# D times x in the main loop's state sums: a product with a diagonal matrix on TensorE in place of an instruction of VectorE

**Profiler page.** The page is one execution under the profiler, slowest core; times in us unless marked ns, Lnnn a source line. Parts: engine busy times, 40 slices in busy tenths (PEclk is TensorE's granted clock), DMA queues, the critical chain, the costliest instruction groups (busy, mean ns, idle before and its releaser), DMA issues. The chain is left out here.

```text
span 1377.8 us, 19808 instructions
## 1 busy us (share of the span) xinstructions
PE 1158.5 (84%) x6200; PEld 380.4 (28%) x6201; DVE 1166.0 (85%) x2119; ACT 1048.3 (76%) x1357; POOL 114.7 (8%) x117
## 2 busy tenths in 40 slices
PE   5577588999999969999999999999999976726991
PEld 2233111222222211111111111111111116616991
DVE  7988488999999989999999999999999975933441
ACT  5668488999999979999999999999999970101320
POOL 0011410000000000000000000000000001135034
PEclk9789555555555579999999999999999998757995
DMA  5488792211121046777867577776667509003223
GB/s 171 135 269 268 279 224 54 46 26 45 47 46 32 16 125 153 171 162 174 206 159 182 133 170 184 177 183 146 155 152 173 118 21 301 3 19 96 67 86 99
DMA packets 91867, 181.60 MB, mean 132 GB/s; under 512 B 17952, under 2 KB 50272, under 8 KB 88416
## 3 DMA queue, kind: packets, MB, share of 16 engines
q1 hardware_dynamic: 85568, 174.17, 49.4%
q0 software_dynamic: 2048, 4.20, 1.0%
q10 hardware_dynamic: 4160, 2.10, 0.6%
HBM read 136.91 MB, written 43.52 MB: 131 GB/s over the span
## 5 line engine op out<-in xcount | busy, mean ns | idle before, releaser
L948 ACT ACTIVATE main_prob<-main_score 128x1024 f32<-128x1024 f32 x512 | 490.4, 1041 | 27.2 <-PE main_score L963 27.2
L795 DVE CUSTOM_DVE_ANT_0 max_over<-max_second,max_over 128x512 f32<-128x512 f32 x512 | 313.1, 706 | 19.9 <-ACT max_over L789 19.9
L789 ACT ACTIVATE max_over<-max_gap 128x512 f32<-128x512 f32 x512 | 305.3, 598 | 32.2 <-PE max_second L777 25.2
L963 PE MATMUL main_score<-q_stack,k_stack 96*128 96x512 bf16 x1024 | 289.0, 385 | 45.6 <-ACT main_prob L948 32.1
L776 PE MATMUL max_gap<-k_max,q_max 32*128 32x512 bf16 x512 | 296.0, 581 | 27.1 <-PEq L223 15.5
L777 PE MATMUL max_second<-k_max,q_max 32*128 32x512 bf16 x512 | 307.5, 603 | 0.0
L1011 DVE TENSOR_TENSOR_SCAN main_state<-main_decay,main_state 128x1024 f32<-128x1024 f32 x128 | 292.6, 2286 | 15.4 <-ACT main_decay L940 13.4
L976 PE MATMUL main_head_out<-main_prob,main_v_cols 128*32 128x512 f32 x2048 | 273.5, 606 | 1.3 <-ACT main_prob L948 0.6
L963 PEld LDWEIGHTS main_score<-q_stack,k_stack 96*128 96x128 bf16 x1024 | 68.8, 97 | 384.4 <-ACT main_prob L948 288.7
L1026 DVE TENSOR_TENSOR main_state<-main_state,scan_c_rows 128x1024 f32<-128x1024 f32 x128 | 155.7, 1216 | 0.0
L1020 DVE TENSOR_TENSOR main_state<-scan_u,scan_b_rows 128x1024 f32<-128x1024 f32 x128 | 153.4, 1198 | 0.0
(11 more groups left out here) (153 smaller groups left out, 864.6 us busy)
## 6 DMA issues: line engine op xcount, KB each, us to landing
scan_dt<-dt SPq DMA_DIRECT2D x64, 512.0 KB, 5.2
scan_u<-u SPq DMA_DIRECT2D x64, 512.0 KB, 6.7
k_stack<-k_parts SPq DMA_DIRECT2D x48, 192.0 KB
q_stack<-q_parts SPq DMA_DIRECT2D x16, 576.0 KB
q_max<-q_parts SPq DMA_DIRECT2D x32, 256.0 KB
zgate<-proj_zg SPq DMA_DIRECT2D x8, 512.0 KB, 4.8
xconv<-proj_xc SPq DMA_DIRECT2D x8, 512.0 KB, 5.2
dt<-proj_dt SPq DMA_DIRECT2D x8, 512.0 KB, 4.5
```

Source lines behind the costliest of these rows:

```text
L789: act.activation(over[n % BUFFERS][:], gap[n % BUFFERS][:], ACT.Relu).then_inc(gap_cut, 1)
L795: dve.tensor_tensor_reduce(out=over[n % BUFFERS][:], in0=second[n % BUFFERS][:], in1=over[n % BUFFERS][:], op0=ALU.add, op1=ALU.max, scale ...
L948: act.activation(prob[step % PROBS][:, x % 2 * 2:x % 2 * 2 + 2, :], score[x % 2][:], ACT.Exp, scale=SCALE).then_inc(exp_done, 1)
L963: mm = pe.matmul(score[x % 2][:, k, :], k_stack[g][:, h * SEQ + m * P:h * SEQ + (m + 1) * P], q_stack[g][:, h * SEQ + c * HALF:h * SEQ + ( ...
```

**Starting point.**

- time, median of 3: 1379.94 us (1379.74 to 1379.99)
- the profiled execution's own time: 1379.5 us
- its span, first to last instruction: 1377.8 us
- VectorE busy: 1166.0 us (85%)
- TensorE busy (matmul): 1158.5 us (84%)
- ScalarE busy: 1048.3 us (76%)
- first and last pair sum start: 510.0 us, 1130.2 us
- TensorE's granted clock, 600 to 700 us: 1.00

**Reference program.**

```python
def step(h, inp):
    dt_t, B_t, C_t, x_t = inp
    dA = jnp.exp(dt_t[:, :, None] * A[None])
    h = dA * h + (dt_t * x_t)[:, :, None] * B_t[:, None, :]
    y_t = jnp.sum(h * C_t[:, None, :], axis=-1)
    return (h, y_t)
_, ys = lax.scan(step, h0, (...))
y = ys.swapaxes(0, 1)
y = y + x_conv * D_param
y = y * jax.nn.silu(z_branch)
return y @ W_out
```

**Modification.** A matrix `d_diag` with D on its diagonal is made for each of the four channel groups at the start of the main loop. The first pair sum of each sub-block is preceded by a product of it with x, which starts the accumulation in `scan_out`; the pair sums all add to it. The gate is one instruction that reads `scan_out`. TensorE waits for the gate of the sub-block before (`y_done`) where it waited for `d_added`.

```diff
-        with_d = sb("with_d", [P, HALF])
+        d_diag = sb("d_diag", [P, SUBS, P])
...
-        d_added, y_done = sem("d_added"), sem("y_done")
+        d_ready, y_done = sem("d_ready"), sem("y_done")
...
                 s, r = y // (TPSUB // 2), y % (TPSUB // 2)
                 pe.wait_ge(hc_done, 2 * y + 2)
-                if r == 0 and s:
-                    pe.wait_ge(d_added, s)
+                if r == 0:
+                    if s:
+                        pe.wait_ge(y_done, s)
+                    else:
+                        pe.wait_ge(d_ready, SUBS)
+                    pe.wait_ge(gate_loaded[s % 2], 64 * (s // 2 + 1))
+                    pe.matmul(scan_out[:], d_diag[:, s % SUBS, :], xc[s % 2][:], start=True, stop=False)
...
-                                       start=r == 0, stop=r == TPSUB // 2 - 1)
+                                       start=False, stop=r == TPSUB // 2 - 1)
...
-                q = s % SUBS
-                dve.scalar_tensor_tensor(with_d[:], xc[s % 2][:], d_cols[:, q:q + 1], scan_out[:], ALU.mult, ALU.add).then_inc(d_added, 1)
-                dve.wait_ge(d_added, s + 1)
-                dve.tensor_tensor(y_gated[:, s, :], with_d[:], zg[s % 2][:], ALU.mult).then_inc(y_done, 1)
+                dve.tensor_tensor(y_gated[:, s, :], scan_out[:], zg[s % 2][:], ALU.mult).then_inc(y_done, 1)
...
             dve.wait_ge(d_loaded, 32)
+            for q in range(SUBS):
+                dve.tensor_scalar(d_diag[:, q, :], ident[:], d_cols[:, q:q + 1], None, ALU.mult).then_inc(d_ready, 1)
             times_b(0)
```

**Effect.** New time over old: 1.0102, so slower.

The changed kernel takes 1394.63 us (median of 5, 1392.52 to 1396.08) against 1379.74 us before (median of 5, 1378.49 to 1379.99): 14.9 us more, a ratio of 1.0102 with a 95% interval of 1.0091 to 1.0113. The prediction was 1398 us, in a range of 1393 to 1405 us.

What follows compares the result with a forecast made beforehand. ScalarE and TensorE together were taken to pace the main loop. To 1379.74 us, 16 products at 1.15 us add 18.4 us; VectorE's freed 11.9 us returns nothing, and last gate and setup about cancel: 1398 us, range 1393 to 1405 us.

Steps and rivals of the forecast that it cites:

- ScalarE and TensorE pace the loop, and VectorE does not: Main loop: ScalarE waits 64 times for TensorE, 25.9 us; VectorE waits 28 times for ScalarE's decay, 12.4 us.
- ScalarE never wait for VectorE: Main loop: all 64 of ScalarE's waits, 25.9 us, are for TensorE, none for VectorE.
- the freed VectorE time is worth nothing in the loop: Main loop: 741 ns off VectorE in each of 16 sub-blocks, about 11.9 us, becomes longer VectorE waits, not time.
- The 0.7 us that the prediction expected back at the last gate: End of the main loop: the last gate, without VectorE's removed instruction, gives back about 0.7 us.
- The four setup products: Start of the loop: four small products with the identity take about as much as the last gate returns, about 0.7 us.
- the place in front of the pair sum passes the whole product on to ScalarE: Before each sub-block's first pair sum: another 1.1 us delays the exponential by 1.1 us, and nothing behind gives it back.
- the price of one product: TensorE, each of 16 added products: two passes of 0.55 us, 1.1 us, or 1.15 us with weights and form change.
- The 0.05 us for the larger weights and the change of form: TensorE, at each added product: some 0.05 us for larger weights and the change of tile form, within the 1.15 us.

**Why the direction was right and the size 3 us too large.**

**The main cause of the outcome** is that TensorE's 16 added products each make ScalarE wait for its scores: 0.87 us more per product, 13.9 us in all, and the main loop is 14.0 us longer (646.4 against 632.4 us from the first to the last exponential) of the 14.9 us between the medians. With the product kept and VectorE's instruction put back the kernel took 1393.57 us, as slow as the changed one; with the product alone taken out it took 1381.16 us, against 1380.11 us for the kernel before; with each product given twice 1407.16 us.

**That ScalarE and TensorE pace the loop, and VectorE does not**, was predicted from the waits of the kernel before: ScalarE waited 25.9 us for TensorE and never for VectorE, while VectorE waited for ScalarE's decay. That held. VectorE was busy 613.7 of 634 us in the loop, ScalarE 606.8 and TensorE 594.4, so by busy time VectorE looks the tightest. Yet with its 11.9 us gone and no product added, the loop took 632.3 us instead of 632.4 us. What decided here was who waited for whom. The prediction also had ScalarE never wait for VectorE; it does so once in the changed kernel, for 0.4 us at the start of the loop.

**That the freed VectorE time is worth nothing in the loop** held as well: put back beside the product, the 11.9 us left the loop at 646.5 against 646.4 us, and VectorE's waits for the decay fell from 28.9 to 17.1 us. The 0.7 us that the prediction expected back at the last gate did not come. That gate does end 0.7 us sooner after the last exponential, but VectorE's wait before the next stage grew from 1.41 to 2.50 us, and the stage starts 0.3 to 0.4 us later; the cause of that is open. The four setup products, priced at about 0.7 us, took VectorE 1.4 us and made ScalarE wait 0.4 us.

**That the place in front of the pair sum passes the whole product on to ScalarE** held: the wait there went from 0.40 to 1.27 us, and to 2.12 us with two products. Moved six exponentials on, to where TensorE waited 0.21 us in the changed kernel, the product cost 9.6 us instead of 14.0 us in the loop.

**The step that missed is the price of one product.** The prediction put it at 1.15 us: two passes of 0.55 us, a mean over 64 passes of the projection, and 0.05 us for weights and form. Measured were 0.87 us, 0.43 to 0.44 us per pass. The projection's mean was too high for two reasons. First, a part of those passes ran at a lower granted clock. Two groups of eight of them in the kernel before:

```profile
45.99 5.38 PE L405 MATMUL proj_ring<-proj_xnT,proj_w_in 128*128 128x512 f32 x8 [12.61 <-ACT proj_xnT L487]
...
55.24 3.70 PE L405 MATMUL proj_ring<-proj_xnT,proj_w_in 128*128 128x512 f32 x8 [0.39 <-ACT proj_xnT L487]
```

TensorE's granted clock was 0.50 from 46 to 49 us, where the first four passes of the first group start, 0.80 from 49 to 50 us, and 1.00 from 50 us to the end of that group; from 55 to 59 us it was 1.00, as in the main loop (510 to 1130 us). Busy time over count is 0.67 us in the first group and 0.46 us in the second. Second, a pass is recorded with 0.59 us where the next one starts after 0.43 to 0.44 us, so a busy time divided by a count holds the rest of the last pass: at the granted clock of 1.00 the 32 passes of the new products were busy for 16.4 us, 0.51 us each, because the two of a product take 0.43 + 0.59 = 1.02 us. The right price is the distance between starts, and it stood in the trace of the kernel before: in the second group a pass lasts 0.59 us, so the eight starts are (3.70 - 0.59) / 7 = 0.44 us apart. 16 x 0.87 us would have given 1394 us.

The 0.05 us for the larger weights and the change of form is shown by no run. What the runs show in its place: from a product to a product 0.87 us pass, from a product to the pair sum in column tiles 0.94 to 0.95 us, so 0.07 to 0.08 us for that step. This was made up at the front, as the product starts 0.45 us after the scores where the pair sum had started 0.54 us after them.

**What to carry to other kernels.**

Before work is moved off an engine that looks full, look at who waits for it: an engine that itself waits for another, and that none waits for, returned nothing here (11.9 us less work, 632.3 against 632.4 us for the loop). Then look whether the engine that takes the work has idle time at that very place in its order: here TensorE waited 0.21 us before the scores ahead, and each product still reached ScalarE with 0.87 us. Price an added instruction by the distance between starts of such instructions back to back, at the clock of the stage where it will stand, not by busy time over count from another stage: here that is 0.44 us against 0.55 us per pass. Where the two engines that pace the loop waited at most 0.3 us (TensorE) and 0.5 us (ScalarE) at a time, the one other place tried hid a third of the cost, 4.4 of 14.0 us.

**What the runs showed of the hardware.**

At TensorE's granted clock of 1.00, in the main loop, the 16 float32 products of 128x128 by 512 columns stand in the changed kernel's trace as 32 MATMUL instructions. Two of them, those of one product, are busy for 1.02 us, each is recorded with 0.59 us, and so they start 0.43 us apart. Where the product was given twice, the second started 0.87 us after the first (716.37 and 717.24 us). Of the bf16 scores of 96x128 by 512 columns, two instructions are busy for 0.60 us and four for 1.04 us, so they start (1.04 - 0.60) / 2 = 0.22 us apart. A float32 product thus held TensorE for 0.87 us and a bf16 one of as many columns for 0.22 us, a quarter of that.

The recorded idle time of VectorE is short by the overlap that a waiting instruction did not have, some 0.08 us each time (the scan at 713.94 us of the changed kernel starts 0.08 us before the gate's end). Gaps of up to 0.15 us are put down to no engine: in 634 us of the loop 4.8 us of them in the kernel before, and 9.1 us with VectorE's instruction and the product both left out. So in that second kernel the 11.9 us of removed work showed up as only 1.5 us more of waits put down to ScalarE (13.4 us before, 14.9 us then, over the whole loop), though 6.3 us of it had become idle time.

VectorE's wait at the end of the main loop was 1.41 us in the two kernels whose last gate is two instructions, and 2.50 to 2.67 us in the four where it is one. No run shows why.
